# Inverse root of the second route moved from GpSimd to ScalarE and VectorE in the recurrence stage

**Profile.** One profiled execution on the slowest core, in us unless ns is written; L12 is line 12 of the kernel. 1 busy time (PEld: TensorE's weight loads), 2 busy tenths in 40 slices (PEclk: granted clock), 3 DMA queues, 4 the chain that ended last, 5 costly groups with the idle time before them and its releaser, 6 DMA issues.

```text
span 1370.0 us, 33072 instructions
## 1 busy us (share of the span) xinstructions
PE 1007.4 (74%) x11963; PEld 737.2 (54%) x11963; DVE 1070.2 (78%) x3207; ACT 719.3 (53%) x1541; POOL 793.7 (58%) x670
## 2 busy tenths in 40 slices
PE   4657768677786565799999964676664599999950
PEld 2224455555555454588888852343333388788840
DVE  2386798989989884689888845998888589788845
ACT  3344353553534221567777744656665477777730
POOL 3332257566655516457777651268888757777650
PEclk9677778696876656699999985766676699999985
DMA  5100101111110102369788833122111669788839
GB/s 133 53 23 26 49 25 61 36 50 45 64 60 30 59 3 98 131 220 307 253 278 289 274 103 114 34 81 70 39 39 46 221 217 297 251 271 289 285 109 348
DMA packets 78625, 184.33 MB, mean 135 GB/s; under 512 B 16735, under 2 KB 44826, under 8 KB 68224
## 3 DMA queue, kind: packets, MB, share of 16 engines
q1 hardware_dynamic: 51280, 142.04, 31.0%
q0 software_dynamic: 17280, 35.70, 7.4%
q10 hardware_dynamic: 9904, 4.49, 1.2%
HBM read 131.20 MB, written 52.79 MB: 134 GB/s over the span
## 4 chain that ended last, share of the span: by engine, by line
PE 30%; DVE 23%; POOL 21%; issue 14%; ACT 6%; DMA 4%; SPq 1%; POOLq 0%; DVEq 0%; ACTq 0%
POOL xs L653 11%; POOL res L703 6%; PE ps L1739 6%; PE ps L1959 2%; PE ps L1961 2%; PE ps L1960 2%; DMA res<-orow,idt 2%; PE ps L1971 2%; PE ps L1973 2%; PE ps L1972 2%; DVE prod L829 2%; PE ps L1777 2%; DVE t_p L833 1%; PE ps L1797 1%; ACT y L1401 1%
## 5 line engine op out<-in xcount | busy, mean ns | idle before, releaser
L703 POOL DMA_INDIRECT res<-orow,idt x284 | 295.3, 1040 | 124.2 <-issue 81.8
L653 POOL DMA_INDIRECT xs<-ysc,slot_u x256 | 281.4, 1099 | 114.4 <-issue 73.9
L1149 DVE TENSOR_TENSOR hidl<-hidf,hidh 128x512 fp32r<-128x512 f32 (+1 forms) x320 | 198.6, 636 | 19.7 <-ACT hidh L1593 14.0
L1591 ACT ACTIVATE hidf<-ps,wb 128x512 f32<-128x512 f32 (+1 forms) x320 | 198.5, 655 | 5.7 <-PE ps L1961 4.9
L1959 PE MATMUL ps<-yTh,wb 128*128 128x512 f32 (+1 forms) x320 | 126.5, 395 | 0.0
L1971 PE MATMUL ps<-hidh,wb 128*128 128x512 f32 (+1 forms) x320 | 124.6, 389 | 0.0
L1961 PE MATMUL ps<-yTh,wb 128*128 128x512 f32 (+1 forms) x320 | 119.2, 373 | 0.0
L1960 PE MATMUL ps<-yTl,wb 128*128 128x512 f32 (+1 forms) x320 | 119.1, 372 | 0.0
L1973 PE MATMUL ps<-hidh,wb 128*128 128x512 f32 (+1 forms) x320 | 117.8, 368 | 0.0
L1972 PE MATMUL ps<-hidl,wb 128*128 128x512 f32 (+1 forms) x320 | 117.4, 367 | 0.0
L1601 ACT ACTIVATE out_t<-ps,wb 128x512 f32<-128x512 f32 (+1 forms) x80 | 51.4, 642 | 113.9 <-PE ps L1973 113.9
(11 more groups left out here) (293 smaller groups left out, 2567.4 us busy)
## 6 DMA issues: line engine op xcount, KB each, us to landing
wb<-wblob SPq DMA_DIRECT2D x80, 1032.0 KB
xt<-xs SPq DMA_DIRECT2D x62, 288.0 KB
wblob<-hl SPq DMA_DIRECT2D x16, 512.0 KB
fin<-res SPq DMA_DIRECT2D x14, 512.0 KB, 10.6
hidf<-res SPq DMA_DIRECT2D x10, 512.0 KB, 4.2
res<-orow,idt POOLq DMA_INDIRECT x284
xs<-ysc,slot_u POOLq DMA_INDIRECT x256
rs<-res SPq DMA_DIRECT2D x8, 512.0 KB, 4.4
```

The source lines that it names most:

```text
L653: pool.indirect_dma_start(xs[:, :], bass.IndirectOffsetOnAxis(slot_u[:, g % 2, k, n:n + 1], 0), ysc[:, g % 2, n, :], None).then_inc(s(f"mo ...
L703: pool.indirect_dma_start(res[m][:, :], bass.IndirectOffsetOnAxis(idt[:, t % IR, j:j + 1], 0), orow[:, t % OR, j, :], None, bounds_check=2 ...
L1149: ve.tensor_tensor(hidl[:, t % 2, c, 0:n], hidf[:, t % 2, c, 0:n], hidh[:, t % 2, c, 0:n].bitcast(F32), ALU.subtract)\
L1591: ins = act.activation(hidf[:, t % 2, c, 0:n], ps[:, c, 0:n], ACT.Gelu_apprx_tanh, bias=b_col)
```

**Old kernel.**

| | before |
|---|---|
| median of 3 runs | 1366.52 us (1366.06 to 1366.82) |
| the profiled execution's own time | 1372.05 us |
| its span in the profile | 1370.0 us |
| mean granted TensorE clock | 0.798 |
| TensorE matmul busy | 1007.4 us (74%) |
| VectorE busy | 1070.2 us (78%) |
| ScalarE busy | 719.3 us (53%) |
| GpSimd busy | 793.7 us (58%) |
| scatter of tokens, both MoEs (`send`) | 256 DMAs, mean 1099 ns each on GpSimd |

**Reference program.**

```python
def _layernorm(x, axis=-1, eps=1e-05):
    m = jnp.mean(x, axis=axis, keepdims=True)
    v = jnp.var(x, axis=axis, keepdims=True)
    return (x - m) / jnp.sqrt(v + eps)
...
    rkv = jnp.einsum('blh,hu->blu', inputs, W_rkv) + b_rkv
    r, k, v = jnp.split(rkv, 3, axis=-1)
    r = jax.nn.sigmoid(r)
    k = jnp.exp(k)
    kv = k * v
    u = jnp.concatenate([kv, k], axis=-1)
...
    _, y = jax.lax.associative_scan(combine, (a, u), axis=1)
    u1, u2 = jnp.split(y, 2, axis=-1)
    x = (u1 + gamma * kv) / (u2 + gamma * k + 1e-06) * r
    return jnp.einsum('blu,uh->blh', x, W_o) + b_o
...
    logits = xf @ router_w.T
    probs = jax.nn.softmax(logits, axis=-1)
    topk_probs, topk_idx = jax.lax.top_k(probs, TOP_K)
...
    x = x + _L0_attn_b_ref(_layernorm(x, axis=-1), ...)
    x = x + _L0_ffn_ref(_layernorm(x, axis=-1), ...)
```

**Change tried.** The router's layernorm of the groups 0 to 6 no longer has its power on GpSimd. ScalarE computes exp(-0.5 ln v) in two activations (`inverse_root`), VectorE refines it by one Newton step, r(1.5 - 0.5 v r²), in three small operations, and a fourth makes the shift. Only the last group's power stays on GpSimd. GpSimd's `linrec_power` now stands behind four sends of a group (blocks 0 to 3) instead of five, of which the first two close the pass before; before the change it was the first four that closed it. VectorE's and ScalarE's orders within a pass are set anew; for example `route_tanh` stands before `rows`, and the scan of `l_u1` stands ahead of most of the slot computation. The core of the diff ("..." marks what is left out):

```diff
+        r_root = sb("r_root", [BPB])
+        r_half = sb("r_half", [BPB])
...
             linrec_power(0)
             for b in range(B + 2):
                 if b >= 3:
-                    send(B + b - 3, 4)
+                    for n in range(2, 4):
+                        send(B + b - 3, n)
                 if b + 1 < B:
                     linrec_power(b + 1)
                 if b >= 3:
-                    for n in range(5, BPB):
+                    for n in range(4, BPB):
                         send(B + b - 3, n)
-                if 1 <= b <= B:
+                if 2 <= b <= B:
+                    for n in range(2):
+                        send(B + b - 2, n)
+                if b == B:
                     route_power(B + b - 1)
-                if 2 <= b <= B:
-                    for n in range(4):
-                        send(B + b - 2, n)
...
                 def values_in(b, half):
                     here = slice(Q * half, Q * half + Q)
+                    ve.wait_ge(s("l_k"), b * GPB + half + 1)
...
+                    rooted = 1 <= b < B
...
+                    if state:
+                        values_in(b, 0)
...
+                    if state:
+                        ve.wait_ge(s("l_k"), (b + 1) * GPB)
+                        k_u2 = ch.mark(ve.tensor_tensor_scan(flat(l_u2), flat(l_dec), flat(l_k[p]), 0.0, ALU.mult, ALU.add))
...
+                    if more:
+                        ch.wait(k_u2)
+                        k_u2 = ch.mark(ve.tensor_copy(l_k[1 - p][:, :, 0:1], l_u2[:, :, P:P + 1]))
                     if route:
+                        ch.wait(k_top)
+                        ve.tensor_tensor(dlt[:, :], top[:, :, 1], top[:, :, 0], ALU.subtract).then_inc(s("moe_dlt"), 1)
...
+                        values_in(b, 1)
+                        ch.wait(k_u2)
...
+                        ve.wait_ge(s("moe_tanh"), g + 1)
+                        ve.tensor_scalar(w12[:, 0, :], tnh[:, :], -0.5, 0.5, ALU.mult, ALU.add)
+                        k_w = ch.mark(ve.tensor_scalar(w12[:, 1, :], tnh[:, :], 0.5, 0.5, ALU.mult, ALU.add))
...
+                    if state:
+                        ve.wait_ge(s("l_kv"), (b + 1) * GPB)
+                        k_u1 = ch.mark(ve.tensor_tensor_scan(flat(l_u1), flat(l_dec), flat(l_kv), 0.0, ALU.mult, ALU.add))
                     if route:
+                        ch.wait(k_w)
+                        for k in range(2):
+                            ins = ve.tensor_tensor(ohw[:, k], oh[:, k], bc(w12[:, k, :], 2, E), ALU.mult)
...
+                    if back:
+                        k_rmv = moments(k_rsum, r_stats, r_mv, "moe_y", r * BPB)
...
                     if state:
                         ch.wait(k_u1)
                         k_u1 = ch.mark(ve.tensor_copy(carry[:, :], l_u1[:, :, P]))
+                    if rooted:
+                        ve.wait_ge(s("moe_root"), b)
+                        ve.wait_ge(s("moe_var"), r + 1)
+                        k_n = ch.mark(ve.scalar_tensor_tensor(r_half[:, :], r_rstd[:, :], -0.5, r_root[:, :], ALU.mult, ALU.mult))
+                    if route:
+                        ch.wait(k_at)
+                        k_slot = ch.mark(ve.tensor_reduce(slot[:, :, :], at[:, :, :, :], AXX, ALU.add))
+                    if rooted:
+                        ch.wait(k_n)
+                        k_n = ch.mark(ve.tensor_tensor(r_half[:, :], r_half[:, :], r_root[:, :], ALU.mult))
                     if route:
                         ch.wait(k_slot)
                         ve.tensor_copy(slot_u[:, g % 2], slot[:, :, :]).then_inc(s("moe_slot"), 1)
+                    if rooted:
+                        ch.wait(k_n)
+                        k_n = ch.mark(ve.scalar_tensor_tensor(r_rstd[:, :], r_half[:, :], 1.5, r_root[:, :], ALU.add, ALU.mult))
                     if state:
+                        ch.wait(k_u1)
+                        k_u1 = ch.mark(ve.scalar_tensor_tensor(flat(l_u1), flat(l_kv), lam[:, 1:2], flat(l_u1), ALU.mult, ALU.add))
+                    if rooted:
+                        ch.wait(k_n)
+                        ve.tensor_tensor(r_shift[:, :], r_shift[:, :], r_rstd[:, :], ALU.mult).then_inc(s("moe_rstd"), 1)
+                    if state:
+                        ve.wait_ge(s("l_den"), b + 1)
                         ve.wait_ge(s("l_inv"), b + 1)
                         k_q = ch.mark(ve.scalar_tensor_tensor(flat(l_u2), flat(l_u2), l_const[:, 0:1], flat(l_inv), ALU.add, ALU.mult))
-                        ch.wait(k_u1)
-                        k_u1 = ch.mark(ve.scalar_tensor_tensor(flat(l_u1), flat(l_kv), lam[:, 1:2], flat(l_u1), ALU.mult, ALU.add))
                         ch.wait(k_q)
                         k_q = ch.mark(ve.scalar_tensor_tensor(flat(l_u2), flat(l_u2), 2.0, flat(l_inv), ALU.subtract, ALU.mult))
                         ch.wait(k_u1)
                         ch.mark(ve.tensor_copy(l_kv[:, :, 0], carry[:, :]))
                         ch.wait(k_q)
-                        ch.link(ve.scalar_tensor_tensor(flat(l_u1), flat(l_u2), -1.0, flat(l_u1), ALU.mult, ALU.mult))
+                        ch.wait(k_u1)
+                        k_q = ch.mark(ve.scalar_tensor_tensor(flat(l_u1), flat(l_u2), -1.0, flat(l_u1), ALU.mult, ALU.mult))
+                        ch.wait(k_q)
                         ve.wait_ge(s("l_r"), b + 1)
                         if b >= 1:
...
+                def inverse_root(b):
+                    act.wait_ge(s("moe_var"), B + b)
+                    act.activation(r_root[:, :], r_rstd[:, :], ACT.Ln).then_inc(s("moe_log"), 1)
+                    act.wait_ge(s("moe_log"), b)
+                    act.activation(r_root[:, :], r_root[:, :], ACT.Exp, scale=-0.5).then_inc(s("moe_root"), 1)
+
...
                     if b >= 1:
                         output(b - 1, 0)
                         output(b - 1, 1)
+                    if b >= 2:
+                        route_tanh(B + b - 2)
                     if b + 1 < B:
                         rows(b + 1)
-                    if b >= 2:
-                        route_tanh(B + b - 2)
                     if b < B:
                         logarithm(b)
                     if b + 1 < B:
                         turned(b + 1)
+                    if 1 <= b < B:
+                        inverse_root(b)
                     if b < B:
                         reciprocal(b)
```

More of the change, by code:

```diff
@@ L1242, in iteration @@
                     if more:
-                        rows_added(b + 1, halves_added(b + 1))
+                        k_rs = halves_added(b + 1)
+                        rows_added(b + 1, k_rs)
                         ve.wait_ge(s("r_took"), b + 2)
                         k_sum = sums((b + 1) * BPB, stats)
+                    if state:
+                        values_in(b, 0)
                     if route:
@@ L1262, in iteration @@
                         k_idx = ch.mark(ins)
-                    if state:
-                        ve.wait_ge(s("l_k"), (b + 1) * GPB)
-                        k_u2 = ch.mark(ve.tensor_tensor_scan(flat(l_u2), flat(l_dec), flat(l_k[p]), 0.0, ALU.mult, ALU.add))
+                    if more:
+                        ch.wait(k_u2)
+                        k_u2 = ch.mark(ve.tensor_copy(l_k[1 - p][:, :, 0:1], l_u2[:, :, P:P + 1]))
                     if route:
+                        ch.wait(k_top)
+                        ve.tensor_tensor(dlt[:, :], top[:, :, 1], top[:, :, 0], ALU.subtract).then_inc(s("moe_dlt"), 1)
                         ch.wait(k_idx)
@@ L1270, in iteration @@
                         residual(b - 1, 0)
-                    if more:
-                        ch.wait(k_u2)
-                        ch.mark(ve.tensor_copy(l_k[1 - p][:, :, 0:1], l_u2[:, :, P:P + 1]))
                     if route:
-                        ve.tensor_tensor(dlt[:, :], top[:, :, 1], top[:, :, 0], ALU.subtract).then_inc(s("moe_dlt"), 1)
                         ch.wait(k_idxf)
@@ L1281, in iteration @@
                         residual(b - 1, 1)
-                    if state:
-                        values_in(b, 0)
                     if route:
@@ L1287, in iteration @@
                     if state:
-                        ch.wait()
+                        values_in(b, 1)
+                        ch.wait(k_u2)
                         ve.scalar_tensor_tensor(flat(l_u2), flat(l_k[p]), lam[:, 1:2], flat(l_u2), ALU.mult, ALU.add)\
@@ L1296, in iteration @@
                         k_tot = ch.mark(ve.tensor_copy(tot[:, :, :], total))
-                    if state:
-                        values_in(b, 1)
-                    if route:
+                        ve.wait_ge(s("moe_tanh"), g + 1)
+                        ve.tensor_scalar(w12[:, 0, :], tnh[:, :], -0.5, 0.5, ALU.mult, ALU.add)
+                        k_w = ch.mark(ve.tensor_scalar(w12[:, 1, :], tnh[:, :], 0.5, 0.5, ALU.mult, ALU.add))
                         ch.wait(k_tot)
@@ L1302, in iteration @@
```

(20 more changed lines are left out.)

**Predicted.** GpSimd's queue was taken to bound the recurrence between 906 and 1075 us. Four passes (9.6 us), the shorter last pass (about 3) and less backlog (about 3), together 15 us, gave 1352 us, range 1346 to 1361.

**Outcome.** Faster: a run takes 0.69% less time than it did.

The changed kernel takes 1356.83 us (median of 5 runs, 1355.59 to 1360.8) against 1366.52 us: a ratio of 0.9931 with a 95% interval of 0.9914 to 0.9948, 9.7 us or 0.7% less.

What follows compares the result with a forecast made beforehand.

Steps and rivals of the forecast that it cites:

- What was said of the MoE: Second MoE from its first tile on: starts from the same conditions, so should shift as a whole with the 15 us.
- Four passes at 2.4 us: Recurrence stretch where GpSimd sets the pace: four passes each 2.4 us shorter, 9.6 us together.
- The shorter last pass: Last pass with slots to compute, ahead of the second MoE's first tile: about 3 us less.
- Less backlog of sends behind it: Sends queued on GpSimd behind the last pass, ahead of the first tile: less backlog, about 3 us less.
- The limit behind GpSimd: Recurrence passes after the change: VectorE becomes the limit at some 27.4 us, with GpSimd just under it at 26.8.
- four small operations: VectorE in each changed pass: four small dependent operations for the route's power, put at 0.8 us.
- The rival for slower: VectorE's Newton step waits for ScalarE's root behind transposed rows: passes 30.5 us, kernel 1371 us; chance of slower 0.08.

**Why the prediction was right, and where its terms and its second limit missed.**

**The main cause.** Taking the route's power out of GpSimd's queue is what made the kernel faster. With only the power moved and every order as before, it took 0.9901 of the time before; with every new order but the power still on GpSimd, 0.9992; the change as a whole took 0.9931. In the kernel before GpSimd issued sends and powers from 906.64 to 1074.7 us without once waiting for data, so its own work set the time there, and one power with its shift took 3.0 us of it. The prediction named this limit, and it was right.

**What was said of the MoE.** The prediction let the MoE shift as a whole with its first tile. It did: 293.14 us from that tile to the end before, 293.16 after.

**The size: 14.5 us forecast, 9.7 measured** by the medians; in the profiles the stretch from the recurrence's first power to the MoE's first tile fell by 10.8 us. A pass is measured here from one group's expert slots, written by VectorE, to the next group's; five passes lie ahead of the first tile. The three terms of the sum add up to 15.6 us, which the prediction rounded to 15. They gave 11.1 us, and 0.3 us were lost ahead of the first slots.

- *Four passes at 2.4 us, 9.6 us in all.* The count failed. The second to fourth of the five passes fell by 2.55, 2.71 and 1.91 us, 2.4 on average. The first one had taken 26.03 us already: none of the route's powers lies in it (they started at 902.86 and 933.78 us, its slots at 906.18 and 932.21), and GpSimd's queue only began to fill at 906.64. It took 26.18 us after. The four gave 7.0 us. That the rate came out is luck, as the limit that made it was another one (below).
- *The shorter last pass, about 3 us.* It gave 0.3 us: 27.67 before, 27.35 after. ScalarE waited 1.92 us for a token buffer (the rows that the sends read) that was still being sent, and VectorE then waited 3.22 us for its inputs and 2.36 us for the router's logits. With a third token buffer that pass took 24.6 us, so about 3 us were there to be had; VectorE was busy for only 21.7 of these 24.6 and still waited 0.85 us for its inputs and 1.96 us for the logits.
- *Less backlog of sends behind it, about 3 us.* The size was right, the reason was not. From the last slots to the first tile it was 27.23 us before and 23.48 after, 3.75 us less. Before, no backlog stood there: the sends of the group ahead ended at 1049.90 us, just when the slots (started at 1049.63) were written, and GpSimd then took one more route power ahead of the sixteen DMAs of the new group. After, the DMAs start right behind the slots of 1038.46 us. In GpSimd's timeline, three lines of the kernel before and one of the changed kernel:

```profile
1049.92 2.61 POOL L625 TENSOR_TENSOR r_rstd<-r_rstd,neg_half 128x8 f32<-128x8 f32 x1
1052.61 0.80 POOL L626 TENSOR_TENSOR r_shift<-r_shift,r_rstd 128x8 f32<-128x8 f32 x1
1053.58 1.97 POOL L653 DMA_INDIRECT xs<-ysc,slot_u  x1 [0.17 <-issue]
...
1038.91 1.83 POOL L655 DMA_INDIRECT xs<-ysc,slot_u  x1 [2.05 <-DVE slot_u L1357]
```

This power and its shift held the sends back by 3.66 us, nearly all of the 3.75.

**The limit behind GpSimd.** The prediction said that VectorE would limit the pass at 27.4 us. The number came out, 27.5 us, for another reason, so this agreement is luck. VectorE's busy time in the second to fourth passes rose only from between 25.9 and 26.1 us to 26.2; its four small operations, put at 0.8 us without a row behind the figure, thus cost at most 0.1 to 0.3 us. What held the pass was a loop that still went through GpSimd: its power for the recurrence, then eight DMAs of sends, then ScalarE, which had to wait 1.99 us for them to land before it could overwrite the tokens, then transposes, logits (at the lower TensorE clock) and the next variance. A third token buffer took that wait to 0 and the passes to 26.2 us, with VectorE busy for 26.1 of them. The old order of sends, with six DMAs behind the power, took it to 0.15 us and the passes to 26.3 us; there both VectorE and GpSimd's queue were full. So GpSimd, which the prediction put at 26.8 us, and VectorE end within 0.2 us of each other, and the new place of the power, behind four blocks' sends, gave back some of what the removal of the route's power had gained.

**The rival for slower**, that VectorE stops at the Newton step for ScalarE's root, did not come: the root was ready in these passes. It is real all the same. Where the old order of sends was put back into the changed kernel, the first pass had that wait, 2.13 us, and took 28.4 us.

**What to carry to other kernels.**

When an engine with a fixed-order queue is saturated, work moved off it pays at the rate of that queue only for the passes in which the queue is already full, and only down to the next loop: follow it through the buffers as well as the engines. Count the passes from the trace, by the time from one pass's product to the next and by whether the moved work lies in them, before multiplying. A small operation that is put earlier in such a queue pushes back whatever frees a buffer behind it, and an extra buffer can be worth as much as an order.

**What the runs showed of the hardware.**

GpSimd's power of 128x8 values took 3.59 us in the changed kernel, where VectorE's scan of 128x1032 values had begun just before it, from 969.82 to 972.12 us against the power's start at 970.00. With the index searches put ahead of the scan, the scan began 0.92 us behind the power's start: the power took 1.67 us, though the scan ran beside its last 0.75 us, and the shift of 128x8 behind it took 1.46 us instead of 0.20. What was held back moved with the scan. The Trainium skill's page "SBUF — State Buffer", section "Who interferes with whom", states that a VectorE instruction with two SBUF inputs contends with a GpSimd instruction that reads SBUF. The scan reads two such inputs, and by that rule the trace agrees, with 3.59 against 1.67 us.

The sixteen small matmuls of the router's logits took 1.92 us at a granted clock of 1.00 in one pass of the kernel before (1001.9 to 1004.0 us; 2.44, 2.13, 2.97 and 3.07 in the other four of the five passes). In every pass of the changed kernel but the first of the five they took 3.55 us, at 0.50 in the one shown (992.5 to 996.0 us), that is at the lower of the two levels, 1.2 instead of 2.4 GHz. Ahead of those at 1.00 the granted clock was 1.00 throughout, and TensorE had been busy for 3.24 of 3.30 us and then for 0.66 of 2.60; ahead of those at 0.50 it was busy for 7.00 of 7.00 us at 0.76 and then for 1.96 of 4.50 at 0.86. These 1.6 us lie on the loop too. With three token buffers the same matmuls took 2.1 to 3.2 us in the five passes, and VectorE waited for them only in the last and lighter one, for 1.96 us. How much of the 27.5 us would go with the clock alone was not tried.

The logarithm and the exponential of 128x8 values took ScalarE 0.21 us each and brought no further table load: two loads of 1.28 us stand in a pass, before and after.
